# A decoder block whose state-space core is computed one batch at a time instead of four, with its bias products paired over two heads

## The chip, the cores and the metric

The kernel runs on one core of a Trainium2 chip. Its engines work at the same time, each through its own queue in program order, and they wait for each other by semaphores only: TensorE (PE; its weight loads are shown as PEld), VectorE (DVE), ScalarE (ACT), GpSimd (POOL) and SyncE (SP, which issues the DMAs). Matrix products go into eight PSUM banks of 128 x 512 words. GpSimd doesn't touch PSUM here. The metric is the device time of one execution in microseconds (us), as the median of several runs.

## The reference

One decoder layer over 16 batches of 128 tokens of width 128: x + attention(norm x), then x + retention over a context, then x + feed-forward with quantised products. The change is in the first part alone, whose core is this (4 heads of 64 values, a state of 128 channels, of which the first 64 are rotated):

```
Bm = _state_rmsnorm(B_raw, B_norm_w)[:, :, None, :] + B_bias[None, None]
Cm = _state_rmsnorm(C_raw, C_norm_w)[:, :, None, :] + C_bias[None, None]
...
Bm = _apply_rotary_pairs(Bm, phase)
Cm = _apply_rotary_pairs(Cm, phase)
...
state = a_t[..., None, None] * state + b_t[..., None, None] * prev_outer + g_t[..., None, None] * curr_outer
y_t = jnp.einsum('bhpn,bhn->bhp', state, q_t) + D_param[None, :, None] * v_t
...
y = y / rms * out_norm_w * jax.nn.silu(z)
return jnp.einsum('bsi,di->bsd', y, W_out)
```

The kernel doesn't scan. Per batch and head it forms gram = K^T Q over the 128 channels (a 128 x 128 matrix over pairs of tokens), multiplies it by exp(decay) and applies it to the values.

## The kernel before

All loops are written out in Python, and each engine's program is in its own function, in the order in which it runs. After the norms and the projections of the small channels comes a **projection loop** over the 16 batches (PE `project_and_turn`, ACT `turned`, DVE `norm_bc`, POOL `rotate`). It makes z and v by one 128x512 product, and it turns the normed and rotated keys and queries into channels by tokens, `rotT`. ACT takes them from PSUM and writes SBUF.

Then comes the **core**, four batches (a quad, g) at a time:

- PE, `core`: eight bias products of a quad (L1185). Each takes one head's bias matrix `mb` (65 rows: cosines, sines and a one) against the features `featT` of four batches, 512 columns in float32. Then for each batch n: the decay exponents in bfloat16 (one product of 512 columns L1194, four of 128 L1197, one of 512 L1199), the four gram products (L1204), and for the batch before it the four products with the values (L1214). Then come the turn of the gated values of batch n-2 (L1161, L1162) and the output projection of batch n-3 (L1167, L1168).
- DVE, `core`: eight additions PSUM + `rotT` to `kq` (L889), then per batch weights = gram x decay (L899, PSUM and SBUF), y = PSUM + SBUF in two halves (L907), yg = y x silu(z) (L914, both inputs in SBUF), and for a batch of the last quad the sum into x (L871, both inputs in SBUF) and its statistics (L698). In the first quad DVE also rounds the feed-forward weights, three instructions each (L919 to L921 for `w1`, L923 to L925 for `w2`).
- ACT: the exponential of the decays (L534), the squares of y (L539), the copies of the turned values (L510) and of the output (L515), and once per quad a square root (L520), whose function table has to be loaded, and that of the exponential after it.
- POOL: `scale_values`, two instructions per batch (L327 `vc`, L331 `dv`), all in a row as soon as the coefficients `dcoef` are there. `dcoef` is the end of a chain of seven small DVE instructions (L856 to L862).

The next part, retention, begins when all 16 sums of x and their statistics are there.

Of the kernel before, what the change touches and what calls it, by code (L numbers as in the profile page):

```python
# [8 lines left out]
BF16 = mybir.dt.bfloat16  # L9
# [6 lines left out]
QUAD = 4  # L16
# [19 lines left out]
def bass_decoder_block(nc, a, out):  # L36

    with ExitStack() as ctx:
# [3 lines left out]
        def sem(name):  # L42
# [36 lines left out]
        selb = sb("selb", [12, H, 128], BF16)  # L79
        nindb = sb("nindb", [12, H, 128], BF16)  # L80
# [32 lines left out]
        cumT = sb("cumT", [12, B, S], BF16)  # L113
# [71 lines left out]
        mb = hb_row  # L185
# [7 lines left out]
            hqT_psum hqT_ready hro_ready hsl_ready kq_ready kv_psum lam_ready ln3_rstd ln_mv  # L193
            ln_stats ln_std mb_ready mb_t memset_done nmr_ready o_kept o_psum outer_ready part_ready
            pr_abs pr_ready prod_ready q_psum q_small qk_ready qk_t qs_ready ret_kept ret_psum
            rg_ready rotT_psum rotT_ready rot_cos rot_ready rot_sin rr_ready rrs_ready rsd_ready
            rsq_ready shift_psum sin_ready small sp_abs sp_exp sp_u stored tp_tanh val_ready
            vc_ready w0_loaded w1_loaded w2_loaded w_abs w_sum w_tern wgt_ready wout_ready wv_ready
            wv_sum x1_ready x2_ready x3_ready xb_ready xdT_psum xdT_ready xd_ready xn2T_kept
            xn2T_psum xn2_ready xnT_fetched xnT_kept xnT_psum xnT_ready xn_ready xo_psum xo_ready  # L200
            xr_ready y_psum y_ready y_sq y_std ygT_psum ygT_ready yg_ready yr_ready zv_ready
# [40 lines left out]
        def _(sp_):  # L242
# [11 lines left out]
            for tile, name in ((identb, "identb"), (identh, "identh"), (upper, "upper"), (shift, "shift"), (negb, "negb"), (selb, "selb"),  # L254
                               (nindb, "nindb"), (fm1, "fm1"), (fm2, "fm2"), (onw, "onw"), (w_out, "w_out"), (g_b, "g_b")):
# [1235 lines left out]
```

## Time and profile before

| | us |
|---|---|
| median of 3 runs | 316.24 (315.88 to 316.39) |
| the profiled execution | 312.89 |
| its span, first to last instruction | 311.0 |
| busy in the span: PE / DVE / ACT / POOL | 239.0 / 244.8 / 164.9 / 145.7 |
| projection loop | from 45 to 68 |
| core | from 68 to 156 |
| retention and feed-forward | from 156 to the end |

The profiled execution is 3.35 us below the median of the runs, and its span is 1.9 us below its own time. Busy shares over the span don't say what bounds a stage: for that one reads windows of a stage and what each engine waited for there. A PE record ends when its data has left the array, so neighbouring PE records overlap; the distance from start to start says what a group costs.

### The profile page before, as it was taken

How to read it: one execution, taken by the hardware profiler on the slowest of the kernel's cores; microseconds unless marked ns; L12 is line 12 of the kernel's file. 1: busy time of each engine (PE TensorE's matmuls, PEld its weight loads, DVE VectorE, ACT ScalarE, POOL GpSimd, SP SyncE). 2: the span in 40 equal slices, each digit the busy share in tenths (PEclk: the TensorE clock that was granted, in tenths of full speed). 3: DMA queues.
4: the chain of work that ended last, by engine and by line, in shares of the span. 5: the costliest groups of instructions: out<-in, count | busy, mean ns of one | idle time of the engine just before them, and what ended most of it. 6: DMA issues, size and time to landing. Idle time of an engine off the chain costs nothing. (4 is left out here: it accounts for less than half of the span.)

```text
span 311.0 us, 4441 instructions
## 1 busy us (share of the span) xinstructions
PE 239.0 (77%) x1222; PEld 151.7 (49%) x1230; DVE 244.8 (79%) x633; ACT 164.9 (53%) x393; POOL 145.7 (47%) x221
## 2 busy tenths in 40 slices
PE   0794259999989999999759999888777854877463
PEld 0441244444846848758634575555534431544352
DVE  4688999996885685775637797999997888899953
ACT  1497457962352444534533254427117871899854
POOL 0239017769960000000019999969979385610110
PEclk9999576999999999999959999999899975899967
DMA  7660100000000000000001000000000000000101
GB/s 195 143 197 0 34 2 0 1 2 2 0 0 2 0 0 3 0 0 3 0 2 34 13 22 11 17 8 1 2 1 0 1 0 0 2 17 24 30 20 48
DMA packets 10862, 6.50 MB, mean 21 GB/s; under 512 B 2236, under 2 KB 10198, under 8 KB 10840
## 3 DMA queue, kind: packets, MB, share of 16 engines
q1 hardware_dynamic: 10840, 6.24, 7.4%
q8 instruction: 10, 0.16, 0.2%
q14 instruction: 12, 0.10, 0.1%
HBM read 5.19 MB, written 1.05 MB: 20 GB/s over the span
## 5 line engine op out<-in xcount | busy, mean ns | idle before, releaser
L359 POOL TENSOR_TENSOR zv<-zv 128x512 f32<-128x512 f32 x32 | 39.9, 1268 | 1.3
L341 POOL TENSOR_TENSOR x<-x,o_b 128x512 f32<-128x512 f32 x4 | 6.0, 1494 | 68.8 <-ACT xn L561 68.8
L1264 PE MATMUL bank<-zv,upper 128*128 128x512 f32 x64 | 32.2, 612 | 1.9 <-POOL zv L359 1.9
L1325 PE MATMUL bank<-vc,w 128*128 128x512 f32 x32 | 19.6, 699 | 12.1 <-DVE rotT L1022 12.1
L1185 PE MATMUL bank<-featT,hb_row 65*128 65x512 f32 x64 | 28.1, 592 | 0.0
L889 DVE TENSOR_TENSOR kq<-bank,rotT 128x512 f32<-128x512 f32 x32 | 22.0, 690 | 4.3 <-PE bank L1185 4.2
L953 DVE TENSOR_TENSOR zv<-bank,zv 128x512 f32<-128x512 f32 x32 | 20.9, 681 | 5.5 <-PE bank L1264 5.4
L899 DVE TENSOR_TENSOR wgt<-bank,dec 128x512 f32<-128x512 f32 x16 | 11.0, 690 | 15.4 <-PE bank L1204 13.3
L1273 PEld LDWEIGHTS bank<-ident,zv 128*128 128x128 f32 x128 | 17.3, 200 | 11.2 <-DVE zv L959 6.9
L581 ACT ACTIVATE zv<-bank 128x128 f32<-128x128 f32 x16 | 4.4, 275 | 34.3 <-DVE zv L943 17.9
L539 ACT ACTIVATE junk<-zv 128x256 f32<-128x256 f32 x16 | 6.7, 418 | 26.6 <-DVE zv L907 26.6
L1273 PE MATMUL bank<-ident,zv 128*128 128x128 f32 x128 | 18.0, 286 | 3.7 <-DVE zv L959 3.7
L1140 PE MATMUL bank<-w_big,xnT 128*128 128x512 f32 x32 | 18.6, 667 | 1.4 <-ACT xnT L485 1.4
L393 POOL TENSOR_SCALAR hdq<-hm,wsc 128x1 f32<-128x1 f32 x16 | 4.6, 287 | 31.7 <-DVE hm L1032 31.7
L370 POOL TENSOR_SCALAR bcs<-x,mv,rstd 128x128 f32<-128x128 f32 x16 | 13.2, 836 | 12.1 <-DVE rstd L1004 12.1
L1204 PE MATMUL bank<-kq 128*128 128x128 f32 x128 | 18.5, 288 | 0.1
L1264 PEld LDWEIGHTS bank<-zv,upper 128*128 128x128 f32 x64 | 11.2, 192 | 15.1 <-POOL zv L359 11.5
L1185 PEld LDWEIGHTS bank<-featT,hb_row 65*128 65x128 f32 x64 | 11.8, 190 | 13.4 <-issue 12.9
L959 DVE TENSOR_TENSOR zv<-zv 128x512 f32<-128x512 f32 x16 | 17.8, 1109 | 0.6
L1214 PE MATMUL bank<-vc,wgt 128*128 128x128 f32 x128 | 17.1, 276 | 1.4 <-DVE wgt L899 1.4
L1204 PEld LDWEIGHTS bank<-kq 128*128 128x128 f32 x128 | 15.5, 191 | 4.6 <-issue 3.2
L1214 PEld LDWEIGHTS bank<-vc,wgt 128*128 128x128 f32 x128 | 15.6, 192 | 1.6 <-DVE wgt L899 1.6
(239 smaller groups left out, 679.0 us busy)
## 6 DMA issues: line engine op xcount, KB each, us to landing
x<-in_x_dram SPq DMA_DIRECT2D x4, 256.0 KB, 4.3
hbs_row<-in_ctxT_dram SPq DMA_DIRECT2D x16, 64.0 KB, 2.0
out_dram<-xo SPq DMA_DIRECT2D x8, 128.0 KB, 1.8
w<-in_w_dram SPq DMA_DIRECT2D x2, 256.0 KB, 3.2
hb_row<-in_hb_row_dram SPq DMA_DIRECT2D x1, 260.0 KB
hbs_row<-in_hbs_row_dram SPq DMA_DIRECT2D x1, 260.0 KB
w_big<-in_w_big_dram SPq DMA_DIRECT2D x1, 256.0 KB, 3.1
w_q<-in_w_q_dram SPq DMA_DIRECT2D x1, 256.0 KB, 3.0
```

Source lines behind the costliest of these rows:

```text
L359: gp.tensor_tensor(outer[:, n % 2, half_, :].rearrange("p r (h e) -> p r h e", e=XE), keys[:, half_].unsqueeze(3).broadcast_to([128, XE // ...
L370: gp.tensor_scalar(x3[:, g % 2, b, :], x[:, n, :], mv[:, 2, n, 0:1], rstd[:, 2, n:n + 1], ALU.subtract, ALU.mult).then_inc(s["x3_ready"], 1)
L889: ve.tensor_tensor(kq[:, i, :, :], bank[(i + 2) % 4][:, :].rearrange("p (b s) -> p b s", b=QUAD), rotT[:, i // H, bass.ds(QUAD * g, QUAD), ...
L953: ve.tensor_tensor(prod[:, half_, :].rearrange("p r (h e) -> p r h e", e=XE), bank[4 + 2 * (n % 2) + i][:, :].rearrange("p (r h e) -> p r ...
L959: ve.tensor_tensor(part[:, n % 2], prod[:, 0:XE // 2, :], prod[:, XE // 2:XE, :], ALU.add)\
L1140: pe.matmul(bank[4 + b % 2][:, :], xnT[:, b, :], w_big[:, :], start=True, stop=True)\
L1185: pe.matmul(bank[(i + 2) % 4][:, :], mb[:, i, :], featT[:, bass.ds(QUAD * g, QUAD), :].rearrange("p b s -> p (b s)"), start=True, stop=Tru ...
L1204: mm = pe.matmul(bank[2 + b % 2][:, h * S:h * S + S], kq[:, h, b, :], kq[:, H + h, b, :], start=True, stop=True)
L1214: mm = pe.matmul(bank[6 + b % 2][:, h * 128:h * 128 + 128], wgt[:, b % 2, h, :], vc[:, n, (h // 2) * 128:(h // 2) * 128 + 128], start=True ...
L1264: pe.matmul(bank[4 + 2 * (n % 2) + i][:, :], upper[:, :], half_.rearrange("p r d -> p (r d)"), start=True, stop=True).then_inc(s["csum_psu ...
L1273: mm = pe.matmul(bank[1][:, b * S:b * S + S], part[:, n % 2, r, :], ident[:, :], start=(r == 0), stop=(r == XE // 2 - 1))
L1325: pe.matmul(bank[2 + m % 3][:, :], w1[:, c * 128:c * 128 + 128], xdT[:, QUAD * g:QUAD * g + QUAD, :].rearrange("p b s -> p (b s)"), start= ...
```

## The change

The core goes over single batches. In step n, PE now runs gram(n), then `bias_products(n + 1)` and `decay_exponents(n + 1)`, then the values of batch n-1, the turn of n-2 and the output of n-3.

**Bias products** are four per batch and not eight per four batches. Each takes two heads' 64 rotated channels as 128 output rows against 128 columns; the head pair lies on the lower and the upper 64 partitions of PSUM. `mb` is a tile of its own, 128 rows by 8 x 64, and it, `featT`, `selb`, `nindb` and `cumT` have 128 rows, of which those beyond 64, 65 and 12 are zero (GpSimd sets them at the start; `featT` keeps its row of ones at row 64, where `mb` is zero).

**The 64 unrotated channels** get their bias without a product: POOL adds a per-channel constant (`constant_channels`, one instruction per batch, 64 partitions x 1024 elements), and DVE adds the bias products for the 64 rotated ones (`rotated_channels`, two instructions of 64 partitions x 512). y is read from PSUM by one DVE instruction of 128 x 256, not by two of 128 x 128.

**Step 0's** bias products and decay exponents stand inside the projection loop, after batch 13. Ahead of the first gram product PE has five products into an unused bank (`keep_awake`). The loads of `selb` and `nindb` wait for their zeros and go to the end of their group of loads.

```diff
-        mb = hb_row
+        mb = sb("mb", [128, 2 * H, 2 * ROT])
...
+            sp_.wait_ge(s["pad_set"], 2)
+            for tile, name in ((selb, "selb"), (nindb, "nindb")):
+                sp_.dma_start(tile[0:12], a[name]).then_inc(s["w1_loaded"], 16)
...
             gp.memset(ones[:, :], 1.0).then_inc(s["memset_done"], 1)
+            gp.memset(selb[...], 0.0).then_inc(s["pad_set"], 1)
+            gp.memset(nindb[...], 0.0).then_inc(s["pad_set"], 1)
+            gp.memset(cumT[...], 0.0).then_inc(s["pad_set"], 1)
+            gp.memset(mb[...], 0.0).then_inc(s["pad_set"], 1)
+            gp.memset(featT_[...], 0.0).then_inc(s["pad_set"], 1)
...
-            quads(gp, scale_values)
+            def constant_channels(n):
+
+                gp.wait_ge(s["rotT_ready"], n + 1)
+                gp.wait_ge(s["rot_ready"], 2 * B)
+                due(gp, s["vc_ready"], 2 * n - 2)
+                due(gp, s["gram_psum"], n - 1)
+                rows = slice(2 * ROT, D)
+                gp.tensor_tensor(kq[rows, :, n % 2, :].rearrange("p (k h) s -> p k h s", k=2),
+                                 rotT[rows, :, n, :].unsqueeze(2).broadcast_to([D - 2 * ROT, 2, H, S]),
+                                 hb_col[rows].unsqueeze(3).broadcast_to([D - 2 * ROT, 2, H, S]), ALU.add)\
+                    .then_inc(s["kqp_ready"], 1)
...
+            constant_channels(0)
+            gp.wait_ge(s["c_ready"], 1)
+            gp.wait_ge(s["dcoef_ready"], 1)
+            for n in range(B):
+                if n + 1 < B:
+                    constant_channels(n + 1)
+                scale_values(n)
...
+            def rotated_channels(n):
+
+                ve.wait_ge(s["bias_psum"], n + 1)
+                ve.wait_ge(s["rotT_ready"], n + 1)
+                due(ve, s["gram_psum"], n - 1)
...
+            rotated_channels(0)
+
             ve.wait_ge(s["const_ready"], 1)
             ve.wait_ge(s["dots_ready"], NQ)
...
+            for n in range(B + 5):
+                if n < B:
+                    weights(n)
+                if n + 1 < B:
+                    rotated_channels(n + 1)
+                if 1 <= n <= B:
+                    gated_values(n - 1)
+                if n % QUAD == 1 and n >= QUAD and n <= B + 1:
+                    y_factor(n // QUAD - 1)
+                if n >= 5:
+                    first_sum(n - 5)
...
+                if 1 <= n <= B:
+                    y_squares(n - 1)
+                    if n % QUAD == 0:
+                        y_norm(n // QUAD - 1)
+                if 2 <= n < B + 2:
+                    turned_values(n - 2)
+                if n >= 3:
+                    out_kept(n - 3)
...
+                    if n == B - 3:
+                        pe.wait_ge(s["mb_ready"], 1)
+                        bias_products(0)
+                        decay_exponents(0)
...
+            def gram(n):
+
+                pe.wait_ge(s["kq_ready"], 2 * n + 2)
+                pe.wait_ge(s["kqp_ready"], n + 1)
+                due(pe, s["wgt_ready"], n - 1)
```

In DVE's step 1 the three instructions on `w1` follow `gated_values(0)`, in step 2 those on `w2` follow `gated_values(1)`, as before after the same batches.

The start of the core on PE, before: the last two batches of the projection loop, then the first quad's bias products at once, then the steps.

```order
L1140 MATMUL bank<-w_big,xnT 128x512
L1148 MATMUL bank<-ident,bcn 128x128
L1149 MATMUL bank<-ident,bcn 128x128
L1140 MATMUL bank<-w_big,xnT 128x512
L1148 MATMUL bank<-ident,bcn 128x128
L1149 MATMUL bank<-ident,bcn 128x128
L1185 MATMUL bank<-featT,hb_row 128x512 x8
L1194 MATMUL bank<-negb,identb 128x512
L1197 MATMUL bank<-cumT,selb 128x128 x4
L1199 MATMUL bank<-nindb,cumT 128x512
L1204 MATMUL bank<-kq 128x128 x4
```

The same place of the changed kernel, from the turn of batch 13 on: bias products are L1193, decays L1200 to L1205, gram L1221.

```order
L1193 MATMUL bank<-featT,mb 128x128 x4
L1200 MATMUL bank<-negb,identb 128x512
L1203 MATMUL bank<-cumT,selb 128x128 x4
L1205 MATMUL bank<-nindb,cumT 128x512
L1172 MATMUL bank<-w_big,xnT 128x512
L1182 MATMUL bank<-ident,bcn 128x128
L1183 MATMUL bank<-ident,bcn 128x128
L1172 MATMUL bank<-w_big,xnT 128x512
L1182 MATMUL bank<-ident,bcn 128x128
L1183 MATMUL bank<-ident,bcn 128x128
L1116 MATMUL bank<-negb,identb 128x512 x5
L1221 MATMUL bank<-kq 128x128 x4
```

The 8 products of 512 columns in front of the first gram product are gone, and 4 of 128 columns have come, two batches ahead of the loop's end.

DVE around the end of a quad, before:

```order
L907 TENSOR_TENSOR zv<-bank,zv 128x2x64 x2
L914 TENSOR_TENSOR bcs<-zv 128x256
L889 TENSOR_TENSOR kq<-bank,rotT 128x512 x8
L866 RECIPROCAL yr<-ystd 128x4
L899 TENSOR_TENSOR wgt<-bank,dec 128x512
L871 SCALAR_TENSOR_TENSOR x<-bcs,yr,x 128x128
L698 BN_STATS st<-x 128x6
```

DVE in the changed kernel, a step of the steady core with the quad's reciprocal (L904) in it; L918 is the weights, L885 the rotated channels, L926 and L930 y and yg, L909 the sum into x:

```order
L918 TENSOR_TENSOR wgt<-bank,dec 128x512
L885 TENSOR_TENSOR kq<-bank,rotT 64x4x128 x2
L926 TENSOR_TENSOR zv<-bank,zv 128x256
L930 TENSOR_TENSOR bcs<-zv 128x256
L904 RECIPROCAL yr<-ystd 128x4
L909 SCALAR_TENSOR_TENSOR x<-bcs,yr,x 128x128
L721 BN_STATS st<-x 128x6
```

The block of eight additions per quad has become two per batch, between the weights of a batch and the y of the one before it.

POOL in the changed kernel, from the end of the rotations (L319 to L326) on; before, the rotations were followed by 32 instructions of 128x256 alone:

```order
L319 TENSOR_TENSOR rt<-bcn,feat 128x128
L324 TENSOR_TENSOR bcn<-rt 128x2x32
L326 TENSOR_TENSOR bcn<-rt 128x2x32
L338 TENSOR_TENSOR kq<-rotT,hb_col 64x8x128 x2
L348 TENSOR_TENSOR vc<-zv,cval 128x256
L352 TENSOR_TENSOR zv<-zv,dcoef 128x256
L338 TENSOR_TENSOR kq<-rotT,hb_col 64x8x128
L348 TENSOR_TENSOR vc<-zv,cval 128x256
```

One instruction of 1024 elements per partition now stands ahead of each batch's two.

## Rows read from the trace of the kernel before

**Rows 1.** Busy time by window; busy us and count of each engine, then TensorE's clock
```profile
110.00:120.00 10.00, 9.83 (x45) 5.31 (x45) 7.02 (x13) 4.92 (x9) 0.00 (x0) 1.00 0.00 0
150.00:160.00 10.00, 4.60 (x24) 3.28 (x23) 5.22 (x22) 5.58 (x16) 0.20 (x1) 0.71 0.01 2
```
**Rows 2.** Timeline of one core step; start, us, engine, line, operation
```profile
122.84 1.16 PE L1204 MATMUL bank<-kq 128*128 128x128 f32 x8
123.84 1.06 PE L1214 MATMUL bank<-vc,wgt 128*128 128x128 f32 x8
124.04 0.69 DVE L899 TENSOR_TENSOR wgt<-bank,dec 128x512 f32<-128x512 f32 x1 [0.97 <-PE bank L1204]
124.73 0.27 PE L1161 MATMUL bank<-ident,bcs 128*128 128x128 f32 x1
124.93 0.49 DVE L907 TENSOR_TENSOR zv<-bank,zv 128x128 f32<-128x128 f32 x2 [0.20 <-PE bank L1214]
125.45 0.42 DVE L914 TENSOR_TENSOR bcs<-zv 128x256 f32<-128x256 f32 x1
125.80 0.35 DVE L871 SCALAR_TENSOR_TENSOR x<-bcs,yr,x 128x128 f32<-128x128 f32 x1
126.25 1.16 PE L1204 MATMUL bank<-kq 128*128 128x128 f32 x8
```
**Rows 3.** Groups by line and shape; count, busy us, mean ns, idle before
```profile
L1185 PE MATMUL bank<-featT,hb_row 65*128 65x512 f32 x64 | 28.1, 592 | 0.0
L889 DVE TENSOR_TENSOR kq<-bank,rotT 128x512 f32<-128x512 f32 x32 | 22.0, 690 | 4.3 <-PE bank L1185 4.2
L1204 PEld LDWEIGHTS bank<-kq 128*128 128x128 f32 x128 | 15.5, 191 | 4.6 <-issue 3.2 <-DVE kq L889 1.4
L1185 PEld LDWEIGHTS bank<-featT,hb_row 65*128 65x128 f32 x64 | 11.8, 190 | 13.4 <-issue 12.9 <-DVE kq L889 0.5
L293 POOL TENSOR_TENSOR hb_row<-hb_row,fm 65x1024 f32<-65x1024 f32 x1 | 2.3, 2347 | 0.0
```
**Rows 4.** Timeline before the projection loop, POOL and DVE
```profile
26.30 2.34 POOL L294 TENSOR_TENSOR hbs_row<-hbs_row,fm 65x1024 f32<-65x1024 f32 x1
26.51 2.27 DVE L760 TENSOR_TENSOR sp<-bcs,dtb 128x128 f32<-128x128 f32 x1
28.71 2.34 POOL L296 TENSOR_TENSOR hb_row<-hb_row,hbs_row 65x1024 f32<-65x1024 f32 x1
...
29.42 1.92 DVE L769 TENSOR_SCALAR kq<-kq 128x512 f32<-128x512 f32 x1
```
**Rows 5.** Timeline of the core's first quad, POOL and DVE
```profile
80.02 0.61 POOL L331 TENSOR_TENSOR zv<-zv,dcoef 128x256 f32<-128x256 f32 x1
...
80.37 0.55 DVE L914 TENSOR_TENSOR bcs<-zv 128x256 f32<-128x256 f32 x1
...
80.59 0.80 POOL L327 TENSOR_TENSOR vc<-zv,cval 128x256 f32<-128x256 f32 x1
...
80.84 0.83 DVE L919 TENSOR_SCALAR w<-w,wrc 128x512 f32<-128x512 f32 x1
```
**Rows 6.** Timeline of the projection loop's end
```profile
67.17 0.35 DVE L856 TENSOR_TENSOR sg<-bcs,bcr 128x64 f32<-128x64 f32 x1
67.40 0.32 POOL L314 TENSOR_TENSOR bcn<-rt 128x64 f32<-128x64 f32 x1
...
68.86 0.23 DVE L862 TENSOR_TENSOR dcoef<-dpar,sg 128x64 f32<-128x64 f32 x1
```
**Rows 7.** Timeline of the core's end: last gram, last root, last statistics
```profile
146.83 1.16 PE L1204 MATMUL bank<-kq 128*128 128x128 f32 x8
...
153.26 0.30 ACT L520 ACTIVATE ystd<-ssy,eps 128x4 f32<-128x4 f32 x1
...
156.05 0.29 DVE L698 BATCH_NORM_STATS2 st<-x 128x6 f32<-128x128 f32 x1
```
**Rows 8.** Timeline, POOL's first work after its two first fills
```profile
11.68 0.53 POOL L286 COPY rotT<-xnT 128x128 f32<-128x128 f32 x2 [10.70 <-ACT xnT L432]
```

More of the change, by code:

```diff
@@ L547, in _, with decays @@
-            quads(act, decays)
-            for n in range(B, B + 3):
-                if n < B + 2:
-                    turned_values(n - 2, n)
-                out_kept(n - 3)
-                if n == B:
-                    y_norm(NQ - 1)
+                act.activation(ystd[:, quad], ssy[:, quad], ACT.Sqrt, bias=eps[:, 0:1], scale=1.0 / DI).then_inc(s["y_std"], 1)
+            def decays(n):
+                act.wait_ge(s["decay_psum"], n + 1)
+                due(act, s["wgt_ready"], n - 1)
+                act.activation(dec[:, n % 2].rearrange("p h t -> p (h t)"), bank[1][:, :], ACT.Exp).then_inc(s["dec_ready"], 1)
@@ new lines, in y_squares @@
+            def y_squares(n):
+                act.wait_ge(s["y_ready"], n + 1)
+                due(act, s["y_sq"], n - 3)
+                act.activation(junk2[:, n % QUAD, :], y[:, n, :], ACT.Square, accum_out=ssy[:, n:n + 1]).then_inc(s["y_sq"], 1)
+            decays(0)
+            for n in range(B + 3):
+                if n + 1 < B:
+                    decays(n + 1)
+                if 1 <= n <= B:
[6 more added lines that the diff above has]
+                    out_kept(n - 3)
@@ L1084, in _, with keep_awake @@
             pe.matmul(bank[7][:, 0:H], ones[:, :], hbp[:, :], start=True, stop=True).then_inc(s["const_psum"], 1)
+            def keep_awake(b, count):
+                for _ in range(count):
+                    pe.matmul(bank[b][:, :], identb[:, :], negb[...].rearrange("p h t -> p (h t)"), start=True, stop=True)
             def xn_transpose(n, b, first):
@@ new lines, in weighted_values @@
+            def weighted_values(n):
+                pe.wait_ge(s["wgt_ready"], n + 1)
+                pe.wait_ge(s["vc_ready"], 2 * n + 1)
+                if n == 0:
+                    pe.wait_ge(s["zv_ready"], B)
+                due(pe, s["y_ready"], n - 1)
+                for h in range(H):
+                    pair = slice(h // 2 * 2 * HD, h // 2 * 2 * HD + 2 * HD)
+                    mm = pe.matmul(bank[4 + n % 2][:, h * S:h * S + S], wgt[:, n % 2, h, :], vc[:, n, pair],
+                                   start=True, stop=True)
+                mm.then_inc(s["y_psum"], 1)
@@ L1224, in _ @@
-            pe.wait_ge(s["wout_ready"], 2)
-            quads(pe, core)
-            for n in range(B, B + 3):
-                if n < B + 2:
-                    values_to_channels(n - 2, n)
-                out_project(n - 3, n - 3)
+                pe.matmul(bank[7][:, 0:D], ygT[:, n % 2, 0, :], w_out[:, 0, :], start=True, stop=False)
+                pe.matmul(bank[7][:, 0:D], ygT[:, n % 2, 1, :], w_out[:, 1, :], start=False, stop=True).then_inc(s["o_psum"], 1)
+            pe.wait_ge(s["wout_ready"], 2)
@@ L1231, in _ @@
+            keep_awake(6, 5)
+            for n in range(B + 3):
+                if n < B:
+                    gram(n)
+                if n + 1 < B:
+                    bias_products(n + 1)
+                    decay_exponents(n + 1)
+                if 1 <= n <= B:
+                    weighted_values(n - 1)
+                if 2 <= n < B + 2:
+                    values_to_channels(n - 2)
+                if n >= 3:
+                    out_project(n - 3)
             pe.wait_ge(s["w2_loaded"], W2)
```

267 lines of the change are left out of this document (100 added, 167 removed).

## Prediction

> **What bounds the kernel now.** I read the busy time by window first. In the core TensorE is busy 9.83 of 10 us at full clock, DVE 7.02, and POOL does nothing [rows 1]. The core is PE-bound, from 68 to about 150. The timeline of one step shows what a batch costs: gram products start at 122.84 and again at 126.25, so 3.41 us [rows 2]. Within it gram to values takes 1.00, the four value products 0.89 (123.84 to 124.73). DVE's weights start 1.20 after the gram products do, and its y 1.09 after the value products do; yg and the sum into x follow at 0.35 and 0.38 [rows 2]. On top come the bias products, 28.1 us for 16 batches, 1.76 each, without any idle PE time [rows 3]. So a batch costs PE 5.17 us.
>
> **What PE saves.** The new bias products are four of 128 columns with two heads each. No row shows them with these weights; the value products have the same shape and take 0.89 in a row, the gram products 1.00 [rows 2]. I take 0.89. A step of PE is then 3.41 + 0.89 = 4.30 us (bounds 4.27 to 4.41), 0.87 less than before, 13.9 us over 16 batches. This is the naive gain.
>
> The padding costs nothing: a weight load of 65 rows has 190 ns, one of 128 rows 191 [rows 3]. The Trainium skill ("TensorE: Matmul & The Clock Gate", section LDWEIGHTS) says that a load's time follows its columns and not its rows, and the trace agrees. It also speaks against any gain from padding in PE time.
>
> **The fills and the loads.** POOL gets five fills of together 5632 elements per partition. It sits idle for 10.70 us before its first copy at 11.68 [rows 8]. At the 2.3 ns per element of its two-input work [rows 3] the fills would take 12.9 us, 2.3 more than the idle time, but a fill has no input, and I expect under half of that. I book 0, at worst 2.3. The two loads behind `pad_set` are issued when only the first two fills are needed, so 0. The three bias instructions of POOL halve in size; nothing waits for them.
>
> **The new POOL instruction.** `constant_channels` has 1024 elements per partition. L293 and its neighbours have 1024 too and take 2.35 us [rows 3, 4]. Since 65 against 64 partitions is the same case, I take 2.35. Below, 0.61 for 256 elements gives 2.44; the worst is four times the 0.80 of L327 under DVE's load, 3.2 [rows 5]. Per batch POOL then has 2.35 + 2 x 0.61, and it must be done before the gram products. Until now it was idle here.
>
> **Who blocks whom.** This decides the case. L760 on DVE needs both inputs from SBUF; it starts at 26.51 while POOL's L294 runs, and ends at 28.78, just after that ended at 28.64. It has 2.27 us for 128 elements. L769, which reads and writes SBUF, starts at 29.42 and ends at 31.34, 0.29 after POOL's L296 (31.05) [rows 4]. In the core yg ends 0.29 after POOL's L331 ended (80.63), the next POOL instruction is stretched to 0.80, and L919 waits in turn [rows 5]. So such a DVE instruction waits for the whole POOL instruction that it meets, then holds POOL for about 0.29, and they take turns. The 690 ns of L889, with one input in PSUM, doesn't show it [rows 3]. Affected are yg, the sum into x, the rounding of the weights and the chain to `dcoef`; weights, kq and y are not.
>
> The Trainium skill ("SBUF — State Buffer", section Who interferes with whom) has this as an exclusive lock: DVE with two SBUF inputs, or in a two-port mode, against a POOL instruction that reads SBUF. By it the naive gain fails as in the rows; the trace agrees.
>
> **The start of the core.** Before, POOL's rotations end at 67.72, and `dcoef` is there at 69.09, after a chain that started at 67.17, 1.92 us [rows 6]. Now POOL begins `constant_channels(0)` at 67.8 and holds until 70.15. DVE does its two channels instructions (1.3 us, from the 690 ns [rows 3]) and meets that at 68.4. The chain runs from 70.15 to 72.1. Only then may POOL go on to batch 1: 72.2 to 74.5. PE has idle time: its own first gram waits until 70.3 (the inserted products delay the projection loop by about 1.2, which ends inside this wait, and the five extra products fit in too), and gram(1) starts at 74.6, since it needs POOL. POOL then does vc, dv and constants(2) until 78.3, so gram(2) starts at 78.4.
>
> **Steps 1 and 2 with the rounding.** DVE has four blocked instructions here (yg and three on `w1`), and POOL is never idle, so each waits for one of POOL's. y(0) is ready at 78.5; yg waits for vc(1) and ends 79.4, the first rounding waits for dv(1) (80.3), the second for the constants of batch 3 (2.35, until 82.95), the third for vc(2) (83.9). Then weights(2) 0.65 and the two channels instructions 1.3: gram(3) at 85.9, when PE could have had it at 82.7. Step 2 repeats it with `w2`: yg after the constants of batch 4 (87.2), roundings at 88.1, 89.0 and, past another constants instruction, 91.7. gram(4) starts at 93.8. By row distances alone (4.30 per step, each rounding at some 0.7 us as in [rows 5]) it would start at 87.9. PE has idle stretches of 3.4 us here; after a sparse stretch the clock falls (0.71 of full over 150 to 160 [rows 1]). Most of a fall would lie beside DVE's delay; I book 0.5 us.
>
> **The steady core.** From gram(4) on there are two blocked instructions per batch. POOL starts the constants when the gram products are done, 1.20 into the step, and is at vc and dv when yg comes (4.2 into the step). So yg slips in after vc and the sum into x after dv, with waits of up to 0.6. DVE's own work is 0.65 + 1.3 + 0.45 + 0.35 + 0.38 + 0.29 = 3.4, with the waits about 4.1. POOL: 2.35 + 1.22, three gaps of 0.07 [rows 4], two holds of 0.29, sum 4.36. PE: 4.30. The step is the greatest, 4.36, with all three engines within 0.3 us of each other. 11 steps make 48.0; gram(15) starts at 141.8.
>
> **The end.** Before, 9.51 us lie between the last gram and the end of the last statistics (146.83 to 156.34 [rows 7]). Now ACT has the root with its table load ahead of the copy of the turned values of batch 14, not behind it. It came at 153.26, in front of the last copy [rows 7]. That puts the last output later by between 0 and the 1.6 us of load and root; I take 1.0. The core ends at 141.8 + 9.5 + 1.0 = 152.3, against 156.34: 4.0 us earlier. Less 0.5 for the clock, 3.5. Retention after it is the same code, 0.
>
> **Sum.** Of the 13.9 us saved, 5.9 go into the start (93.8 against 87.9), 0.7 into POOL's step (11 x 0.06), 1.0 into the end, 0.5 into the clock. The remainder of the difference is the first steps, in which the pipeline fills and PE waits anyway, some 2.3. The profiled execution of 312.89 becomes 309.4; it is 3.35 below the median of the runs, and the median becomes 316.24 - 3.5 = 312.7.
>
> **Rivals.**
>
> *The blocking costs little* (0.20). If DVE wins its turns or POOL's instruction is shorter, gram(4) starts near 87.9, steps take 4.30, and the core ends at 87.9 + 47.3 + 10.5 = 145.7: 10.6 us earlier, 305.6. For it: no row has a DVE instruction that met two POOL instructions in a row. Against it: every row of groups 4 and 5 shows the wait in full.
>
> *The sum into x just misses* (0.18), the slower side. Once per quad DVE has a reciprocal of 0.2 us ahead of the sum. Between the forecast start of the sum and POOL's next constants lie only some 0.3 us. If the sum comes second, it waits 2.35. kq has about 0.75 of slack before PE needs it, so each hit costs 1.6 us. With the three quads inside the core that is 4.8: 317.5. It doesn't hit each step, because a late DVE finds the constants done. It turns slower than before from three hits on.
>
> *POOL is the bound* (0.14). If the constants take more than 2.4 us, all of it goes into each step. At 3.2 the steady step is 5.2, and 15 steps cost 12.6: 325.3. At 2.75, 319. It is slower from 2.6 us on.
>
> *The products don't shrink* (0.03): 128-column products with a fresh weight load each could cost as much as 512 columns for four batches. The value products say no. Each batch then costs PE the old 1.76 us for them, and the time is 312.7 + 13.9 = 326.6.
>
> **Chances.** The forecast's own case, 309 to 315.5, has 0.45. Faster by over 0.2% (about what a measurement of this kernel can tell from no change) is 0.64, within it 0.08, slower 0.28. The range for 8 in 10 runs from 305.5 into the slower rivals, to 320.
>
> **What would show it.** Right: chain to `dcoef` starting at 70.1; roundings of 2 us and more; gram starts 4.3 to 4.5 apart from batch 4 on; POOL busy over 80% of the core. Wrong: POOL's new instruction far from 2.35; gram(4) before 90; waits of the sum into x over 2 us; a clock under 0.9 within the steady core.

## The result, and the profile after

| | before | after | change |
|---|---|---|---|
| median of the runs | 316.06 us (4 runs) | 301.50 us (4 runs) | ratio 0.9572 [0.9533, 0.9611] |
| profiled execution | 312.89, span 311.0 | 300.78, span 298.9 | -12.1 |
| DVE's norm loop starts | 44.44 | 42.02 | -2.4 |
| first gram products | 75.86 | 67.63 | |
| gram products of batch 4 | 96.35 | 88.38 | |
| gram products of batch 15 | 146.83 | 132.45 | |
| end of the last statistics | 156.34 | 142.01 | -14.3 |
| from there to the end | 156.55 | 158.77 | +2.2 |

By the medians the gain is 14.6 us (4.6%); the ratio, which counts only runs in the faster of the two states that executions of a kernel fall into, gives 4.3% [3.9 to 4.7]. The forecast was 312.7 with a range down to 305.5: right in its sign, and wrong by 11 us and out of its range. The core was to end 4.0 us earlier and ended 14.3 earlier.

Busy time by window in the steady core, to be held against [rows 1]: busy us and count of PE, PEld, DVE, ACT and POOL, then TensorE's clock.

```profile
110.00:120.00 10.00, 9.90 (x90) 9.53 (x91) 9.43 (x19) 5.86 (x16) 8.10 (x8) 1.00 0.01 2
140.00:150.00 10.00, 5.62 (x18) 3.77 (x19) 3.94 (x17) 3.27 (x9) 2.11 (x3) 0.58 0.02 7
```

PE is still the fullest engine, at full clock, with DVE (9.43 of 10, waits in blocked instructions included) and POOL (8.10) close behind. The timeline of one step, to be held against [rows 2]:

```profile
104.47 1.06 PE L1221 MATMUL bank<-kq 128*128 128x128 f32 x8
105.36 1.06 PE L1193 MATMUL bank<-featT,mb 128*128 128x128 f32 x8
105.70 1.89 POOL L338 TENSOR_TENSOR kq<-rotT,hb_col 64x1024 f32<-64x1024 f32 x1 [0.66 <-PE bank L1221]
...
106.25 0.38 PE L1200 MATMUL bank<-negb,identb 128*128 128x512 bf16 x1
...
106.47 0.39 PE L1203 MATMUL bank<-cumT,selb 128*128 128x128 bf16 x4
...
106.69 0.38 PE L1205 MATMUL bank<-nindb,cumT 128*128 128x512 bf16 x1
...
106.91 1.05 PE L1234 MATMUL bank<-vc,wgt 128*128 128x128 f32 x8
...
107.73 0.61 POOL L348 TENSOR_TENSOR vc<-zv,cval 128x256 f32<-128x256 f32 x1
...
108.42 0.61 POOL L352 TENSOR_TENSOR zv<-zv,dcoef 128x256 f32<-128x256 f32 x1
...
108.46 0.86 DVE L930 TENSOR_TENSOR bcs<-zv 128x256 f32<-128x256 f32 x1
108.47 0.72 PE L1221 MATMUL bank<-kq 128*128 128x128 f32 x5
```

The gram products start 4.00 us apart (104.47, 108.47). The parts are gram 0.89, bias 0.89, decays 0.66, values 0.89, the two turns 0.22 and the output 0.45. Bias has its forecast 0.89. But gram is 0.89 where it was 1.00 before, and the decays 0.66 where the same five products took 0.85 (121.99 to 122.84 in the trace before). POOL's constants take 1.89, and POOL then waits 0.66 for the next gram products. Behind the core, DVE's instructions start at the same distance from the end of the last statistics in the two kernels, to 0.05 us, from 12 to 78 us behind it; further on they part. Two late windows of 10 us, 70 and 140 us behind the core's end, before and then after:

```profile
226.34:236.34 10.00, 6.72 (x30) 3.50 (x28) 9.43 (x24) 2.56 (x4) 8.33 (x11) 1.00 0.00 1
...
296.34:306.34 10.00, 5.66 (x50) 4.51 (x48) 5.70 (x17) 6.93 (x11) 1.14 (x4) 0.77 0.09 26
```
```profile
212.01:222.01 10.00, 5.65 (x21) 3.19 (x20) 9.42 (x24) 2.25 (x3) 8.34 (x11) 0.90 0.00 1
...
282.01:292.01 10.00, 7.38 (x48) 6.12 (x48) 5.47 (x18) 5.66 (x9) 1.13 (x4) 0.52 0.09 28
```

The second window of each has the same products at clock 0.77 in the one and 0.52 in the other, but only part of the 2.2 us falls there. DVE comes 1.2 us later between 78 and 84 us behind the core's end (mean clock 1.00 before, 0.72 after), 0.2 later around 111 us, and 0.8 later from 145 to 151 us (1.00 before, 0.61 after). Over all that follows the first 60 us the mean clock is 0.86 in both: it matters where the stretches at half clock fall. In e3_full_bias and e13_decay_rows65 below the stretch from 78 to 84 us is at 0.50 throughout, and DVE comes 3.9 us later there. The profiled kernels below differ in this part by up to 5 us, between 156.5 and 161.7 (without e9_pool_probe), so I judge small edits by the core and not by the whole.

### The profile page after: what moved, and what is told of

It is laid out like the page before. It is cut to its first block and busy times, and to the rows that moved or that the text cites. A ratio compares the mean times of both kernels' runs of the same rounds, so it can differ in the third digit from the quotient of the medians.

```text
span 298.9 us, 4639 instructions
## 1 busy us (share of the span) xinstructions
PE 222.8 (75%) x1291; PEld 157.8 (53%) x1299; DVE 247.6 (83%) x617; ACT 164.5 (55%) x393; POOL 176.6 (59%) x242
## 5 line engine op out<-in xcount | busy, mean ns | idle before, releaser
L338 POOL TENSOR_TENSOR kq<-rotT,hb_col 64x1024 f32<-64x1024 f32 x16 | 30.3, 1893 | 11.6 <-PE bank L1221 8.8
L1361 PE MATMUL bank<-vc,w 128*128 128x512 f32 x32 | 18.8, 672 | 13.8 <-DVE rotT L1049 13.8
L885 DVE TENSOR_TENSOR kq<-bank,rotT 64x512 f32<-64x512 f32 x32 | 21.9, 686 | 1.0 <-PE bank L1193 0.4
L1221 PE MATMUL bank<-kq 128*128 128x128 f32 x128 | 17.3, 278 | 6.5 <-DVE kq L885 6.5
L397 POOL TENSOR_SCALAR bcs<-x,mv,rstd 128x128 f32<-128x128 f32 x16 | 13.1, 832 | 13.6 <-DVE rstd L1031 13.6
L557 ACT ACTIVATE dec<-bank 128x512 f32<-128x512 f32 x16 | 9.6, 597 | 19.7 <-PE bank L1205 19.6
L1221 PEld LDWEIGHTS bank<-kq 128*128 128x128 f32 x128 | 15.6, 192 | 7.5 <-DVE kq L885 7.2
L319 POOL TENSOR_TENSOR rt<-bcn,feat 128x128 f32<-128x128 f32 x16 | 6.9, 434 | 18.6 <-DVE dotq L862 18.6
L1193 PE MATMUL bank<-featT,mb 128*128 128x128 f32 x128 | 16.9, 275 | 0.0
L1234 PEld LDWEIGHTS bank<-vc,wgt 128*128 128x128 f32 x128 | 16.7, 192 | 0.4
L650 ACT ACTIVATE kq<-bank,eps,hr 128x512 f32<-128x512 f32 x16 | 12.5, 780 | 6.6 <-DVE hr L1061 6.2
```

Source lines behind the costliest of these rows:

```text
L338: gp.tensor_tensor(kq[rows, :, n % 2, :].rearrange("p (k h) s -> p k h s", k=2), rotT[rows, :, n, :].unsqueeze(2).broadcast_to([D - 2 * RO ...
L885: ve.tensor_tensor(kq[rows, i::2, n % 2, :].rearrange("p (k j) s -> p k j s", k=2), bank[0][side, :].rearrange("p (k j s) -> p k j s", k=2 ...
L1193: mm = pe.matmul(bank[0][:, i * S:i * S + S], mb[:, 2 * i:2 * i + 2, :].rearrange("p i d -> p (i d)"), featT_[:, n, :], start=True, stop=True)
L1221: mm = pe.matmul(bank[2 + n % 2][:, h * S:h * S + S], kq[:, h, n % 2, :], kq[:, H + h, n % 2, :], start=True, stop=True)
L1234: mm = pe.matmul(bank[4 + n % 2][:, h * S:h * S + S], wgt[:, n % 2, h, :], vc[:, n, pair], start=True, stop=True)
L1361: pe.matmul(bank[2 + m % 3][:, :], w1[:, c * 128:c * 128 + 128], xdT[:, QUAD * g:QUAD * g + QUAD, :].rearrange("p b s -> p (b s)"), start= ...
```

## Experiments

All times are of the core, from each profile; the ratio is to the kernel before in the same comparison. "gram n" is the start of batch n's gram products.

| kernel | norm loop | gram 0 | gram 4 | gram 15 | last statistics end | step | ratio |
|---|---|---|---|---|---|---|---|
| after | 42.02 | 67.63 | 88.38 | 132.45 | 142.0 | 4.00 | 0.9572 |
| e1_decay_unpadded | 42.20 | 68.62 | 90.53 | 137.79 | 147.7 | 4.30 | 0.9657 |
| e2_before_padded | 45.27 | 77.34 | 97.81 | 145.70 | 155.0 | | 0.9969 |
| e3_full_bias | 43.45 | 69.06 | 88.95 | 132.92 | 142.6 | 4.00 | 0.9620 |
| e4_round_late | 42.91 | 69.40 | 84.51 | 129.53 | 139.6 | 4.00 | 0.9453 |
| e10_slow_constants | 42.64 | 69.27 | 88.31 | 134.82 | 144.8 | 4.00, then 4.14 | 0.9606 |
| e7_const1_early | 42.31 | 67.94 | 91.67 | 135.64 | 146.4 | 4.00 | 0.9722 |
| e6_step0_behind | 42.42 | 68.64 | 88.95 | 133.02 | 142.7 | 4.00 | 0.9551 |
| e11_bias_unpadded | 42.68 | 69.17 | 89.91 | 134.01 | 143.6 | 4.00 | 0.9603 |
| e12_late_rounds_root | 42.09 | 67.73 | 82.84 | 127.86 | 138.0 | 4.00 | 0.9481 |
| e5_no_awake | 42.99 | 69.41 | 90.22 | 134.30 | 143.9 | 4.00 | 0.9627 |
| e13, 65 rows | 42.39 | 68.05 | 88.81 | 132.93 | 142.5 | 4.00 | one run |
| e14, 64 rows | 42.65 | 69.47 | 91.54 | 138.82 | 148.6 | 4.30 | one run |
| e15, 33 rows | 42.20 | 68.11 | 89.92 | 137.20 | 147.3 | 4.30 | one run |

Two things vary without an edit to cause them: the norm loop's start, by up to 1.0 us, and the way from there to gram 0, between 25.6 and 26.5 in kernels that are the same there. The intervals of the ratios are 0.4 to 1.0% to either side.

### Was it the padding?

```diff
- pe.matmul(bank[1][:, h * S:h * S + S], selb[:, h, :], cumT[:, n, :], ...)
+ pe.matmul(bank[1][:, h * S:h * S + S], selb[0:12, h, :], cumT[0:12, n, :], ...)
- pe.matmul(bank[1][:, :], cumT[:, n, :], nindb[...]..., ...)
+ pe.matmul(bank[1][:, :], cumT[0:12, n, :], nindb[0:12]..., ...)
```

> The kernel after, with one part undone: the five decay products of a step read 12 rows again, not 128; nothing else differs. Row-count theory: a weight load of another row count than its neighbours is not pulled ahead of the matmuls before it. Before, the rows show 0.32 us of unexplained idle time of the weight loads ahead of the first 12-row load and 0.26 ahead of the first gram load, and the step's decays took 0.86 where they now take 0.66. So the step grows from 4.00 to about 4.30 us, and 16 of them make about +4.8 us: some 306 against 301.5. Rival (the gaps went because the order of the product groups changed): step 4.00, time 301.5. The prediction on record said that padding costs and saves nothing, which is the rival's number.

Timeline of a step of this kernel:

```profile
107.72 1.06 PE L1221 MATMUL bank<-kq 128*128 128x128 f32 x8
108.61 1.06 PE L1193 MATMUL bank<-featT,mb 128*128 128x128 f32 x8
109.50 0.38 PE L1200 MATMUL bank<-negb,identb 128*128 128x512 bf16 x1
109.82 0.39 PE L1203 MATMUL bank<-cumT,selb 12*128 12x128 bf16 x4
110.05 0.37 PE L1205 MATMUL bank<-nindb,cumT 12*128 12x512 bf16 x1
110.36 1.16 PE L1234 MATMUL bank<-vc,wgt 128*128 128x128 f32 x8
```

The step is 4.30 us for all 11 steady steps. From the 512-column product to the first 12-row one it is now 0.32 and not 0.22; from the last 12-row product to the values 0.31 and not 0.22; the values take 1.00 and not 0.89. Each change of row count costs about 0.1 on one side or both, 0.3 in all. From gram 0 to gram 15 it is 4.35 us more, 3.2 of them in the steady steps. The other 1.2 are in the start. There, ahead of gram 3, DVE waits out two of POOL's constants instructions, with yg and with the third rounding of w1, where it waits out one in the kernel after:

```profile
76.92 2.15 DVE L930 TENSOR_TENSOR bcs<-zv 128x256 f32<-128x256 f32 x1
...
80.62 2.09 DVE L952 TENSOR_SCALAR w<-w,wme 128x512 f32<-128x512 f32 x1
...
84.68 2.07 PE L1221 MATMUL bank<-kq 128*128 128x128 f32 x8 [4.41 <-DVE kq L885]
```

Gram 3 comes 8.42 behind gram 2, and not 6.77. PE's clock falls to half only at the end of that wait (84.4; the kernel after stays at 1.00), and the next distance, 5.85, is shorter than the kernel after's 6.51, so the clock isn't what costs here. By the ratios the loss is some 2.7 us, with intervals that overlap; the distance of the gram products decides it. The other way round, padding alone in the kernel before:

```diff
- selb = sb("selb", [12, H, 128], BF16)
+ selb = sb("selb", [128, H, 128], BF16)
  (nindb and cumT alike; three fills on POOL, the two loads behind them)
```

> The kernel before, with one part of the change done alone: selb, nindb and cumT have 128 rows, zeros below the 12, and the decay products read all of them (three fills on POOL in its idle time ahead of the first copy). Row-count theory: the distance of two gram products inside a quad falls from 3.41 to about 3.11 us, and the time by 16 x 0.3 = 4.8 us, to about 311.3 against 316.06. Rival (order of groups): 3.41 and 316.06.

```profile
122.91 1.05 PE L1211 MATMUL bank<-kq 128*128 128x128 f32 x8
...
126.02 1.05 PE L1211 MATMUL bank<-kq 128*128 128x128 f32 x8
```

3.11 us where [rows 2] has 3.41, as expected. A quad takes 19.68 and not 20.58, which is 0.9 less and not four times 0.3; why the step beside the wide bias products gives less I didn't pursue. Gram 0 to gram 15 is 68.36 against 70.97, 2.6 less and not the 4.8 expected. In the whole time that is lost: in the profiled execution the part behind the core is 3.7 us longer, again from 78 us on, and the runs spread from 311 to 323 us. Then, which row counts:

```diff
- mb[:, 2 * i:2 * i + 2, :]..., featT_[:, n, :]
+ mb[0:NF, 2 * i:2 * i + 2, :]..., featT_[0:NF, n, :]
```

> The kernel after, with the bias products reading 65 rows (mb and featT), as in the kernel before, and the decays left at 128. Only the row counts of these four products differ. Row-count theory: two changes of row count per step come back (128 to 65 to 128); in the kernel before the 65-row loads show 0.21 us of unexplained idle time each. So the step is 4.1 to 4.3 us instead of 4.00, and the time 303 to 306. Rival (only the 12-row loads matter, or only bf16 ones): 4.00, 301.5.

The rival is right: 4.00. 65 rows next to 128 cost nothing. For the next three the diff is that of e1_decay_unpadded, with 0:65, 0:64 and 0:33 in place of 0:12.

> The kernel after, with the decay products reading rows 0 to 64 of selb, nindb and cumT (65 rows; those from 12 on are zero). The 65-row bias products left the step at 4.00, so 4.00 here too if a load's row count counts in halves of the array. If any other row count than the neighbours' costs in these bf16 products, it is 4.30.

> The same with 64 rows. Theory (a load of up to 64 rows occupies another part of the array than the full one and waits for the products before it): 4.30, like 12 rows. Rival (the border lies lower, or only very few rows count): 4.00.

> The same with 33 rows: 4.30 if the border is between 64 and 65 rows, and 4.00 if it is at 32.

Groups of the weight loads from 104 to 128 us, of the kernel with 65 rows and then of the one with 64: count, busy us, mean ns, idle time before them.

```profile
L1203 PEld LDWEIGHTS bank<-cumT,selb 65*128 65x128 bf16 x24 | 1.9, 97 | 0.8
```
```profile
L1203 PEld LDWEIGHTS bank<-cumT,selb 64*128 64x128 bf16 x20 | 1.1, 94 | 1.6 <-issue 1.6
```

With 65 rows the step is 4.00 and the loads lie under the products ahead of them; with 64 or 33 it is 4.30 and they come late, with idle time that nothing in the profile explains. The load itself isn't longer (94 ns against 97). These three had one run each, but all 11 steady distances of each agree to 0.1 us. So the price lies in the step across the border between 64 and 65 rows, and not in the rows. The Trainium skill has a rule for this ("TensorEngine Tiling (Array Packing)", section Key Properties): "Mode switching requires drain"; its section Available Configurations lists modes of 128, 64 and 32 rows. The runs agree with a border at 64, and price it at 0.3 us for the way there and back. A border at 32 they don't show: 12, 33 and 64 rows all give 4.30. That the drain is the mechanism is the page's word; no run here shows it. I had read only the rule on the length of a load.

### POOL's halved bias instructions

```diff
- f1 = fm1[0:nr, 0:nr].unsqueeze(1).broadcast_to([nr, 2 * H, nr])
- gp.tensor_tensor(hb_r, hb_r, f1, ALU.mult).then_inc(s["mb_t"], 1)
+ f1 = fm1[:, :].unsqueeze(1).broadcast_to([NF, 2 * H, D])
+ gp.tensor_tensor(hb_row[...], hb_row[...], f1, ALU.mult).then_inc(s["mb_t"], 1)
  (hbs_row with f2 alike)
```

> The kernel after, with POOL's first two bias instructions at their old size (65x1024, 2.35 us each, where the kernel after has 64x512 at 1.26). The third stays halved. Theory of the front part: DVE's first two instructions behind them wait for these to end (2.27 and 1.92 us before, 0.29 and 0.43 after), and everything behind follows. POOL ends its three 2.2 us later, DVE's rotation start at 42.0 moves to about 43.5 to 44.2, and the time rises by 1.5 to 2.2 us, to about 303.5. Rival (the prediction on record): nothing waits for them, 0.

Timeline of the kernel after, and then of this one:

```profile
25.43 1.26 POOL L305 TENSOR_TENSOR hbs_row<-hbs_row,fm 64x512 f32<-64x512 f32 x1
...
26.58 0.29 DVE L783 TENSOR_TENSOR sp<-bcs,dtb 128x128 f32<-128x128 f32 x1
...
26.76 1.26 POOL L308 TENSOR_TENSOR mb<-hb_row,hbs_row 64x512 f32<-64x512 f32 x1
...
28.48 0.43 DVE L792 TENSOR_SCALAR kq<-kq 128x512 f32<-128x512 f32 x1
```
```profile
26.38 2.34 POOL L305 TENSOR_TENSOR hbs_row<-hbs_row,fm 65x1024 f32<-65x1024 f32 x1
...
26.54 2.33 DVE L783 TENSOR_TENSOR sp<-bcs,dtb 128x128 f32<-128x128 f32 x1
...
29.51 0.84 DVE L792 TENSOR_SCALAR kq<-kq 128x512 f32<-128x512 f32 x1
```

L783 and L792 are L760 and L769 of [rows 4]. With the short instructions they meet a gap and take 0.29 and 0.43; with two long ones L783 waits again, and the norm loop starts 1.43 us later. With all three long, as before, it is 2.4. The start varies by up to 1.0 us without an edit, but ahead of these instructions: from L792's end to the norm loop it is 13.1 us in all three kernels. "Nothing waits for them" was wrong by this. In the profiled execution 0.9 us of the loss is made up again in the core's start: PE's clock falls to half at 83.2, POOL waits 0.87 us for the gram products, and the last two roundings find it idle and take 0.43 each. The core ends 0.6 us later than in the kernel after; the ratio says 1.5 us, with intervals that overlap.

### The blocked roundings

```diff
-                if n == 1:
-                    (three roundings of w1)
-                if n == 2:
-                    (three roundings of w2)
             ve.scalar_tensor_tensor(out=nmr[...], ...)
+            (the six roundings)
```

> The kernel after, with the six roundings of w1 and w2 on DVE moved out of steps 1 and 2 of the core to right behind the factors of the second normalisation, where DVE waits 4.6 us for TensorE. Blocking theory: each of them waits for the POOL instruction that it meets, so gram(4) stands at 88.38 where three engines would allow about 83.1; the core ends 5.0 to 5.3 us earlier, and behind it the six find POOL quiet, cost about 0.7 each and fill idle time: about 296.3. Rival 1 (the start is set by POOL, not by the roundings): 0 to -1. Rival 2: they delay the retention stage by as much as they free: 301.5.

The roundings in the kernel after:

```profile
76.19 2.20 DVE L950 TENSOR_SCALAR w<-w,wrc 128x512 f32<-128x512 f32 x1
78.42 0.72 DVE L951 TENSOR_SCALAR w<-w 128x512 f32<-128x512 f32 x1
...
83.56 2.09 DVE L955 TENSOR_SCALAR w<-w 128x512 f32<-128x512 f32 x1
```

Without them gram 4 follows gram 0 by 15.11 us and not by 20.75. That 5.6 is close to the 5.9 that the prediction gave to the start. Behind the factors five of the six take under 0.5 us each, in DVE's wait, and retention's windows stay as they were. But from gram 0 to gram 15 only 4.7 are left, since POOL now runs ahead and this happens once:

```profile
92.36 1.89 POOL L338 TENSOR_TENSOR kq<-rotT,hb_col 64x1024 f32<-64x1024 f32 x1 [0.23 <-POOL zv L352]
...
92.50 2.04 DVE L930 TENSOR_TENSOR bcs<-zv 128x256 f32<-128x256 f32 x1
```

yg comes 0.14 us too late, waits for the whole constants instruction, and gram 7 comes 4.94 after gram 6: the prediction's slower rival, with yg in the place of the sum into x, and one hit of 0.94. The ratio, 0.9453, is a further 3.8 us below the kernel after.

### Is POOL's speed the bound?

```diff
+ gp.tensor_tensor(flat(rt2), flat(rt1), flat(rt1), ALU.add).then_inc(s["slow"], 1)   # 192 elements
  gp.tensor_tensor(kq[rows, :, n % 2, :]..., ALU.add).then_inc(s["kqp_ready"], 1)
```

> The kernel after, with one instruction of 192 elements (a sum of rt1 with itself into rt2, which nobody reads; some 0.5 us) on POOL just ahead of each constant_channels, behind the same waits. It makes POOL's work per batch about what the prediction on record took it for (2.35 us where 1.89 were measured). Theory of the prediction: the step is POOL's sum, 4.36 us and more, so 11 steady steps cost 4 us more and the first four another 1 to 2: 306 to 307. Rival: POOL waits 0.66 us per step for the gram products, and takes the 0.5 out of that: step 4.00, at most +1 us, 302.5.

The added instruction took 0.51 us. The step stays at 4.00 until gram 9, then becomes 4.14, which is POOL's own cycle (from 116.72 to 120.86):

```profile
116.72 0.51 POOL L339 TENSOR_TENSOR rt<-rt 128x192 f32<-128x192 f32 x1 [0.22 <-issue]
117.30 1.89 POOL L342 TENSOR_TENSOR kq<-rotT,hb_col 64x1024 f32<-64x1024 f32 x1
119.33 0.61 POOL L352 TENSOR_TENSOR vc<-zv,cval 128x256 f32<-128x256 f32 x1
120.03 0.61 POOL L356 TENSOR_TENSOR zv<-zv,dcoef 128x256 f32<-128x256 f32 x1
120.86 0.51 POOL L339 TENSOR_TENSOR rt<-rt 128x192 f32<-128x192 f32 x1 [0.22 <-issue]
```

Gram 0 to gram 15 grows by 0.7 us, near the rival's number. (In its start gram 4 comes 1.7 us sooner, counted from gram 0, since one of the six roundings meets a constants instruction and not two, and gram 5 later again, with PE at half clock from 88.3 on; the two cancel but for 0.1.) Even at the size I gave it, POOL's instruction would have taken little of the gain. The forecast's 4.36 had two holds of 0.29 by DVE on top, and vc and dv show none: 0.61 each.

Why 1.89 and not 2.35?

> The kernel before, with 21 additional sums on POOL behind its scaled values, in the stretch in which it is idle; each has 1024 elements per partition, writes xo, and nobody reads the result before it is overwritten. Seven forms, three of each: two full inputs on 128 rows, one input repeated along the middle axis on 65, on 64 (0 to 63) and on 64 (64 to 127) rows, both inputs repeated on rows 64 to 127 and on 128 rows, and one repeated along the last axis on rows 64 to 127. It asks why constant_channels takes 1.89 us where the bias instructions of 1024 elements take 2.35. If rows decide: 1.9 on all 64-row forms, 2.35 on 65 and 128. If the repeated inputs decide: 1.9 wherever both are repeated, whatever the rows. The time may rise a little, since the y and x sums of DVE meet these.

Groups of this kernel, three of each form (six of the 64-row one):

```profile
L346 POOL TENSOR_TENSOR xo<-bcn,rt 64x1024 f32<-64x1024 f32 x6 | 14.3, 2384 | 0.5
L346 POOL TENSOR_TENSOR xo<-bcn,rt 65x1024 f32<-65x1024 f32 x3 | 7.2, 2395 | 0.2
L346 POOL TENSOR_TENSOR xo<-rt,hb_col 128x1024 f32<-128x1024 f32 x3 | 5.8, 1939 | 0.2
L346 POOL TENSOR_TENSOR xo<-rt,hb_col 64x1024 f32<-64x1024 f32 x3 | 5.8, 1917 | 0.2
L346 POOL TENSOR_TENSOR xo<-bcn 128x1024 f32<-128x1024 f32 x3 | 5.7, 1914 | 0.2
L346 POOL TENSOR_TENSOR xo<-bcn,hb_col 64x1024 f32<-64x1024 f32 x3 | 5.7, 1895 | 0.2
```

Neither guess holds. Rows don't matter (64 and 65: 2.38 and 2.40; 64 and 128: 1.92 and 1.94), and neither does repetition as such. The sums with two inputs that both move on with each element, from different places, take 2.4, and so do the full inputs of L296 in [rows 4] (2.34); where one input stands still for 128 elements (hb_col), or both are the same data (bcn with itself), it is 1.9. constant_channels has hb_col standing still. Only one form had the same data twice, and what lies below this pattern stays open. vc and dv belong to the faster kind too (cval and dcoef stand still for 64 elements): 0.61 for 256 elements and 1.89 for 1024 make 1.67 ns per element and some 0.2 us for the instruction itself. So the forecast's cross-check, four times 0.61 or 2.44, counted that fixed part four times. The kernel with the sums took 329.35 us in its one run, 15 above the median of its comparison, and not a little more; only the durations are read from it.

### Smaller tests

```diff
  constant_channels(0)
+ constant_channels(1)
  gp.wait_ge(s["c_ready"], 1)
  gp.wait_ge(s["dcoef_ready"], 1)
```

> The kernel after, with constant_channels(1) issued ahead of POOL's wait for dcoef, in the 1.77 us that POOL idles there. Blocking theory: it makes the start slower. The chain to dcoef has two SBUF inputs in each of its seven steps; the first waited 1.53 us for constant_channels(0), and the second will now wait 1.7 to 1.9 for constant_channels(1). dcoef comes 1.7 later, DVE's weights(0) with it, and gram(1) about 1.3 later; POOL's scaled values come no later than before. Some +1 us, 302.5. Rival (an idle engine's time is free): POOL is 1.8 us ahead from here on, and the steps 1 to 3 with the roundings get 1 to 2 us faster: 300.

```profile
65.72 3.75 POOL L338 TENSOR_TENSOR kq<-rotT,hb_col 64x1024 f32<-64x1024 f32 x2
...
66.16 1.53 DVE L895 TENSOR_TENSOR sg<-bcs,bcr 128x64 f32<-128x64 f32 x1
...
67.72 1.83 DVE L896 TENSOR_TENSOR sg<-bcs,bcr 128x64 f32<-128x64 f32 x1
...
72.94 1.48 PE L1222 MATMUL bank<-kq 128*128 128x128 f32 x8 [2.37 <-DVE kq L886]
```

Filling POOL's idle time made the kernel slower: the second step of the chain waits as the first did, and gram 1 follows gram 0 by 5.00 and not by 3.91. The size was missed, since PE's longer idle time (2.37 us) has a second price. Windows of this kernel, PE alone:

```profile
74.00:77.00 3.00, 3.00 (x16) 0.50 0.00 0
...
86.00:89.00 3.00, 3.00 (x16) 0.50 0.00 0
```

From 73.6 on, behind the idle stretch that ends at 72.94, and from 83.9 on, within the one that ends at 84.71, the clock is granted at half, 1.2 GHz, and 16 products fit into 3 us, where e4_round_late has 28 in the same window. Gram 4 comes 3.0 us later than in the kernel after, counted from gram 0, and the ratio says 4.7 in all.

e6_step0_behind takes step 0's products out of the projection loop and puts them ahead of keep_awake; e5_no_awake leaves out the five products of keep_awake, whose result nobody uses.

> The kernel after, with the bias products and decays of batch 0 behind the projection loop, where the kernel before had them, and not inside it at batch 13. In the profile of the kernel after DVE's two channels instructions of batch 0 run from 64.6 on, right behind its norm loop. Now they wait for products that end about 1.0 us later than that, and with them the chain to dcoef that stands behind them on DVE; the loop itself is 1.55 us of PE shorter. Theory: gram(0) and all behind it +0.8 to +1.5 us, 302.7. Rival: PE waited for constant_channels(0) there anyway (it fills the time with five products), 0.

> The kernel after, without the five products of keep_awake ahead of the first gram, whose result nobody uses. They end within the wait of gram(0) for POOL's and DVE's channels in the profile of the kernel after, so gram(0) can't come earlier without them. Theory: same time, 301.5, unless TensorE's clock then falls in the first step; where it does, a fall costs as in e7_const1_early (steps of 5.0 us in place of 4.0), at most 2 us here. Rival: they delay gram(0) by up to 0.3 us.

In the whole time neither shows more than what varies anyway. The variation between norm loop and gram 0 lies ahead of POOL's first constants instruction, so I count from its start. In the first `dcoef` then comes 0.85 us later and gram 0 comes 0.60 later (2.82 against 2.22), of which 0.3 is left at the end of the last statistics. In the second gram 0 to the last statistics' end takes 74.5 against 74.4, and the clock stays at 1.00. So e6's mechanism is there, at less than its forecast size, and the rival's 0 isn't right for the start.

```diff
+                if n == B:
+                    turned_values(n - 2)
                 if 1 <= n <= B:
                     y_squares(n - 1)
```

> e4_round_late and one thing more: at the last batch ACT copies the turned values of batch 14 before it squares batch 15 and takes the root with its table load (1.28 + 0.30 us); so far they come behind. In e4_round_late PE waits 2.31 us for that copy, and 10.1 us lie between the last gram and the end of the last statistics. Theory of the end: they become 8.9 us, 1.2 less, and the whole 296.8 against 297.9. Rival (the last sums wait for the root in either case): 10.1 and 297.9.

Missed: from gram 15 to the end 10.1 us, as in e4_round_late. The copy of batch 14 comes early now, but that of batch 15 stands behind root and table load instead. So ACT's root costs the end either way. A part of both 10.1 is the clock: it falls to half at 134.7 here and at 137.0 in e4_round_late, and the last output products take 0.77 and 0.64 us, where they take 0.46 and 0.39 in the kernel after (9.56 in all). Since it falls earlier here, it may hide a small gain. By the profile (295.2 us of span) this is the fastest kernel of the study, but most of its lead over e4_round_late (297.1) lies ahead of gram 0; its ratio, 0.9481, can't be told from e4_round_late's 0.9453. Both are below the kernel after's 0.9572 by about 3 to 4 us.

## Why the prediction was right in sign and wrong in size

The forecast moved the core's end by 4.0 us, and it moved by 14.3. The 10.3 in between lie in four steps. What failed are two terms that the prediction put at nothing, POOL's halved bias instructions ("nothing waits for them") and the padding (it had looked at the length of a load only), and one that it took too large, POOL's constants (2.35 for 1.89):

- **The front: 2.4 us missed.** "The three bias instructions of POOL halve in size; nothing waits for them." L760 and L769 of [rows 4] waited for just these, 2.27 and 1.92 us, and I had used these rows two paragraphs on as the proof of blocking. e3_full_bias, with two of the three instructions long again, brings 1.4 of it back at the norm loop.
- **The first four steps: 3.0.** Forecast from 70.3 to 93.8; with the front's 2.4 taken off 67.9 to 91.4, measured 67.63 to 88.38. The mechanism is as forecast: the chain to dcoef waits for constant_channels(0), the roundings reach 2.20 and 2.09 us, and PE waits 2.96 and 2.25 ahead of grams 3 and 4. Each three roundings took 3.7 us and not 4.5, with constants of 1.89 and not 2.35. That is 1.6 of the 3.0. Another 1.2 is the padding's: without it gram 4 stands 21.91 behind gram 0 in e1_decay_unpadded and not 20.75 (22.07 with 64 rows, 21.81 with 33), by one more constants instruction that DVE has to wait out. Some 0.2 stay open.
- **The steady core: 3.9.** 11 steps of 4.36 were forecast, 48.0 us; they took 44.07. "The padding costs nothing" also said that it gains nothing: 0.30 a step, 3.3 us, shown by undoing it and by its border at 64 rows. I had the clue in [rows 3], 3.2 us of idle time of L1204's weight loads under "issue", and took the step's 3.41 as work. The other 0.6 is POOL's sum of 4.36 over PE's 4.30, which never came to bind.
- **The end: 0.9.** From gram 15 to the end 9.56 and not 10.5. The root does stand ahead of the copy and PE waits 2.31 us for it; to the start of the last output products it is 7.85 us and not 7.31, half of the 1.0 forecast. The clock hides this: before, it falls to half at 154.2, and from there to the end the last batch takes 2.20 us; now its products come ahead of the fall (141.5), and it takes 1.71. In sum the end is as long as before (9.51).

Of what follows the core, "the same code, 0" holds for 78 us and then not for the granted clock; it took 2.2 us back in the profiled executions. Booked at 0.5 for the start, the clock fell nowhere in the first four steps. In e13_decay_rows65, whose core has the same distances, it did fall, at 83.4, and gram 4 came no later (20.76 behind gram 0 against 20.75): the fall lay beside DVE's delay, as the prediction had argued.

Right were PE's 0.89 for the bias products (the rival with 0.03 fell), the fills at 0 (POOL idles 5.50 us behind them, ahead of its first copy), the blocking of DVE by whole POOL instructions, and that the padding doesn't lengthen a load. The 0.87 a batch that the pairing of heads saves is read from the rows of the two kernels (1.76 and 0.89); no run undoes it alone. The rival "the blocking costs little", 305.6, came nearest to the time, and for the wrong reason: the blocking cost what was forecast (5.6 us by e4_round_late). The range ended at 305.5, because it held only rivals to the mechanisms I had costed, and none for an edit booked at nothing.

What would have shown it wrong did: constants at 1.89, gram 4 before 90, gram starts 4.00 apart.

## What to carry to other kernels

An edit that is booked at nothing needs the same look at the rows as the ones that carry the sum: here two of them held 5.7 of the 10.3 us (6.9 with the padding's part in the start), and both had their clue in rows that were already quoted. Keep the row counts of all products in a tight PE loop on the same side of 64, if need be with zeros; idle time of weight loads without a releaser is a hint of it and no proof: L1185's loads of 65 rows have 12.9 us of it [rows 3], and e11_bias_unpadded found no price at 65 rows. And don't fill an idle POOL while DVE sums two SBUF tiles; move such DVE work to where POOL is quiet.

## What the hardware showed that I had not expected

- Matrix products have a border between 64 and 65 rows: a step across it and back costs 0.3 us with five small products in between, and 65 against 128 nothing. The products with 64 rows or fewer were in bfloat16 here, among float32 ones of 128 rows; others weren't tried.
- A POOL sum of 1024 elements per partition takes 2.4 us when two inputs move, 1.9 when one stands still or both are the same data, on 64 as on 128 rows.
- An idle stretch of PE of 2.37 us was followed by half the clock in e7_const1_early. Ahead of gram 3 the clock fell around a stretch of 2.96 or 2.97 us in e3_full_bias and e13_decay_rows65, and it didn't with 2.96 and 2.95 in the kernel after and in e11_bias_unpadded. The length of the idle time alone doesn't tell whether the clock falls, and a fall beside another engine's delay cost nothing (e13_decay_rows65).
